# Transformer block on 8 cores: the last GELU unit split into VectorE steps and a Tanh among the exponents, and turned blocks ahead of the values on SyncE's queue

### What does this kernel compute?

```
xn  = layernorm(x)                                # x: 32 x 256 x 128
q   = xn @ wq.T + bq                              # also keys and values
qh  = q.reshape(16, 32, 256, 8)                   # plain reshape: "heads" are blocks of the batch
a   = softmax(qh @ qh^T / sqrt(128)) @ qh
h   = silu((xn @ w1.T) * s1) * ((xn @ w2.T) * s2) # 128 -> 512
h   = gelu((h @ h1.T) * s_h1)                     # 512 -> 512, exact (erf) form
h   = gelu((h @ h2.T) * s_h2)                     # 512 -> 512
out = x + (a @ wu.T + bu) + (h @ w3.T) * s3       # 512 -> 128
```

### What does the change do?

The last GELU unit (15) is no longer a GELU on ScalarE. VectorE computes x/2 and the inner polynomial of the tanh form in four steps, ScalarE does one Tanh after the fourth exponent, and VectorE makes the result and its two parts in three steps. Unit 15 writes bank 7, not bank 1. TensorE's order becomes: scores of group 0 whole, unit 15, scores of group 1 whole, down(0), groups 2 and 3, down(1) after the weighted values of group 1. On VectorE the third turned block and the flag come earlier. On SyncE's queue the first two turned blocks go ahead of the values' 16 transfers.

```diff
     def hidden_bank(n):
-        return bank[:, (4 + n) % 6]
+        return bank[:, 7] if n == 2 * UNITS - 1 else bank[:, (4 + n) % 6]
...
+            for s in range(TILES):
+                move_turned(s)
             for u in range(TILES):
                 move_values(u)
-            for s in range(SUBS):
+            for s in range(TILES, SUBS):
                 move_turned(s)
...
             def hidden_low(n):
...
-                if n == 2 * UNITS - 1:
+                if n == 2 * UNITS - 2:
                     dve.wait_ge(sem["gelu_done"], n + 1)
                     nc.vector.tensor_copy(high, hidden_bank(n)).then_inc(sem["last_high_done"], 1)
...
+            def late_argument():
+                half_x, inner = o_tok[:, 0], o_tok[:, 1]
+                at = 4 * KB - 1
+                dve.wait_ge(sem["hidden_done"], 2 * UNITS)
+                nc.vector.tensor_scalar(half_x, hidden_bank(2 * UNITS - 1), scales[:, at:at + 1], 0.5, ALU.mult, ALU.mult).then_inc(sem["late_steps"], 1)
+                dve.wait_ge(sem["late_steps"], 1)
+                nc.vector.tensor_tensor(inner, half_x, half_x, ALU.mult).then_inc(sem["late_steps"], 1)
+                dve.wait_ge(sem["late_steps"], 2)
+                nc.vector.tensor_scalar(inner, inner, 4 * GELU_CUBE, 1.0, ALU.mult, ALU.add).then_inc(sem["late_steps"], 1)
+                dve.wait_ge(sem["late_steps"], 3)
+                nc.vector.tensor_tensor(inner, inner, half_x, ALU.mult).then_inc(sem["late_steps"], 1)
+
+            def late_parts():
...
+                dve.wait_ge(sem["late_tanh"], 1)
+                nc.vector.scalar_tensor_tensor(out=inner, in0=inner, scalar=1.0, in1=half_x, op0=ALU.add, op1=ALU.mult).then_inc(sem["late_steps"], 1)
+                dve.wait_ge(sem["late_steps"], 5)
+                nc.vector.tensor_copy(high, inner).then_inc(sem["late_steps"], 1)
+                dve.wait_ge(sem["late_steps"], 6)
+                nc.vector.tensor_tensor(low, inner, high.bitcast(F32), ALU.subtract).then_inc(sem["low_done"], 1)
...
-            for n in range(2 * UNITS):
+            for n in range(2 * UNITS - 1):
...
+                if n == 12:
+                    turn(2)
                 if n == 13:
                     shift()
-                if n == 14:
                     raise_flag()
                 hidden_low(n)
-            turn(2)
+            late_argument()
             add_feed_forward(0)
+            late_parts()
             turn(3)
             add_feed_forward(1)
...
+            def late_tanh():
+                act.wait_ge(sem["late_steps"], 4)
+                nc.scalar.activation(o_tok[:, 1], o_tok[:, 1], ACT.Tanh, scale=2 * GELU_SLOPE).then_inc(sem["late_tanh"], 1)
...
             for n in range(GROUPS):
                 for half in range(2):
                     exponents(n, half)
+                if n == 1:
+                    late_tanh()
...
-                if n == 13:
                     flip_worst()
-            pe.wait_ge(sem["low_done"], 12)
-            scores(0, (0,))
+            pe.wait_ge(sem["low_done"], 14)
+            scores(0, (0, 1))
             hidden(2 * UNITS - 1)
-            pe.wait_ge(sem["low_done"], 14)
-            scores(0, (1,))
+            pe.wait_ge(sem["low_done"], 15)
+            pe.wait_ge(sem["exp_done"], 1)
+            scores(1, (0, 1))
             down(0)
-            pe.wait_ge(sem["low_done"], 16)
-            scores(1, (0,))
-            pe.wait_ge(sem["exp_done"], 1)
-            scores(1, (1,))
-            down(1)
             for n in range(2, GROUPS):
...
                 weighted_values(n - 2)
                 if h == 0 and s >= 2:
                     flip_outputs(s - 2)
+                if n == HALVES + 1:
+                    down(1)
```

More of the change, by code:

```diff
@@ L26 @@
 EPS = 1e-5
+GELU_CUBE = 0.044715
+GELU_SLOPE = float(np.sqrt(2.0 / np.pi))
 SCORE_SCALE = 1.0 / float(np.sqrt(EMB))
@@ L341, in hidden_low @@
                 nc.vector.tensor_tensor(low, hidden_bank(n), high.bitcast(F32), ALU.subtract).then_inc(sem["low_done"], 1)
+            def late_argument():
[10 more added lines that the diff above has]
+            def late_parts():
+                half_x, inner = o_tok[:, 0], o_tok[:, 1]
+                high, low = up_hi[:, TILES - 1, KB - 1], up_lo[:, TILES - 1, KB - 1]
+                dve.wait_ge(sem["late_tanh"], 1)
[4 more added lines that the diff above has]
+                nc.vector.tensor_tensor(low, inner, high.bitcast(F32), ALU.subtract).then_inc(sem["low_done"], 1)
             def judge_weights(n):
@@ L611, in _ @@
             xn_whole(0)
-            for n in range(2 * UNITS):
+            for n in range(2 * UNITS - 1):
                 gelu(n)
-                if n < 2 * UNITS - 1:
+                if n < 2 * UNITS - 2:
                     hidden_high(n)
@@ L690, in hidden @@
                     pe.wait_ge(sem["gated"], 6 + n // 2)
+                elif n == 2 * UNITS - 1:
+                    pe.wait_ge(sem["flag_ready"], 1)
                 else:
@@ L713, in down @@
                 else:
-                    pe.wait_ge(sem["flag_ready"], 1)
+                    pe.wait_ge(sem["late_steps"], 1)
                 for i in range(KB):
@@ L1092 @@
         "q_product q_added q_high_done q_low_done turned moved0 moved1 moved2 moved3 ones_set squared largest_done largest_flipped peak_done peak_spread shift_ready "
-        "weights_judged up_done silu_done gated gated_high_done gated_high_pool gated_low_done gated_low_pool hidden_done gelu_done high_done last_high_done low_done down_done ff_added "
+        "weights_judged up_done silu_done gated gated_high_done gated_high_pool gated_low_done gated_low_pool hidden_done gelu_done high_done last_high_done low_done late_steps late_tanh down_done ff_added "
         "v_spread v_moved0 v_moved1 scores_done exp_done pv_done o_turned o_inverted o_normed o_flipped o_copied projected attention_added tail_copied tail_added "
```

### What does the profiler show before the change?

The page is one execution under the profiler, slowest core; times in us unless marked ns, Lnnn a source line. Parts: engine busy times, 40 slices in busy tenths (PEclk is TensorE's granted clock), DMA queues, the critical chain, the costliest instruction groups (busy, mean ns, idle before and its releaser), DMA issues.

```text
span 92.1 us, 1728 instructions; the slowest of 8 cores (90.9 to 92.1 us)
## 1 busy us (share of the span) xinstructions
PE 81.7 (89%) x630; PEld 55.0 (60%) x630; DVE 64.7 (70%) x139; ACT 70.7 (77%) x100; POOL 23.7 (26%) x34
## 2 busy tenths in 40 slices
PE   3965999989999999999999989789999995989950
PEld 3733887558888888877767665345453543545430
DVE  2379697999678799999444798158798886162730
ACT  6016479999985997765564999999999997999330
POOL 1042679994007899900000000000000000000000
PEclk9999999999999999999999999999999999999995
DMA  2969999300000005545690005500504235400102
GB/s 52 216 131 331 292 334 340 133 0 0 7 0 0 0 6 49 48 38 49 113 384 7 0 0 228 228 0 0 235 25 203 91 143 192 150 0 11 60 14 57
DMA packets 12428, 9.60 MB, mean 104 GB/s; under 512 B 8832, under 2 KB 9984, under 8 KB 12160
## 3 DMA queue, kind: packets, MB, share of 16 engines
q1 hardware_dynamic: 12416, 9.45, 34.9%
HBM read 4.20 MB, written 0.52 MB: 51 GB/s over the span
## 4 chain that ended last, share of the span: by engine, by line
PE 46%; ACT 31%; issue 8%; DMA 7%; DVE 4%; SPq 1%; POOL 0%; ACTq 0%
PE bank L704 31%; ACT probs L576 27%; DMA raw<-in_weights 7%; PE bank L680 4%; DVE up_lo L329 2%; PE bank L718 2%; PE bank L748 2%; PE bank L661 2%; DVE hf L322 2%; ACT probs L540 2%; ACT L505 1%; PE bank L770 1%; PE bank L794 1%; PE bank L650 1%; PE bank L789 0%
## 5 line engine op out<-in xcount | busy, mean ns | idle before, releaser
L576 ACT ACTIVATE probs<-bank,shift 128x1024 f32<-128x1024 f32 x32 | 32.4, 1155 | 0.8 <-PE bank L748 0.7
L770 PE MATMUL bank<-probs,hf 128*32 128x256 f32 x256 | 17.2, 385 | 0.1
L558 ACT ACTIVATE bank<-bank,small 128x512 f32<-128x512 f32 x16 | 10.6, 660 | 7.0 <-PE bank L704 7.0
L704 PE MATMUL bank<-up_hi,w_hi 128*128 128x512 f32 x32 | 13.0, 406 | 0.3 <-DVE up_lo L329 0.3
L704 PE MATMUL bank<-mid_hi,w_hi 128*128 128x512 f32 x32 | 12.9, 403 | 0.0
L704 PE MATMUL bank<-up_lo,w_hi 128*128 128x512 f32 x32 | 12.5, 391 | 0.0
L704 PE MATMUL bank<-mid_lo,w_hi 128*128 128x512 f32 x32 | 12.5, 390 | 0.0
L770 PEld LDWEIGHTS bank<-probs,hf 128*32 128x32 f32 x256 | 6.9, 109 | 5.2 <-ACT probs L576 0.6
L396 DVE STREAM_TRANSPOSE rows<-q_parts 128x256 f32<-128x256 f32 x16 | 9.3, 664 | 0.0
L341 DVE TENSOR_TENSOR up_lo<-bank,up_hi 128x512 fp32r<-128x512 f32 x8 | 5.4, 681 | 3.4 <-ACT up_hi L567 3.3
L404 DVE STREAM_TRANSPOSE o_tok<-bank 128x512 f32<-128x512 f32 x8 | 5.7, 708 | 3.0 <-PE bank L770 3.0
(11 more groups left out here) (85 smaller groups left out, 132.3 us busy)
## 6 DMA issues: line engine op xcount, KB each, us to landing
raw<-in_weights SPq DMA_DIRECT2D x2, 1024.0 KB, 10.1
mid_hi<-rows SPq DMA_DIRECT2D x4, 512.0 KB, 3.1
xn_hi<-rows SPq DMA_DIRECT2D x2, 512.0 KB, 3.3
xn_lo<-rows SPq DMA_DIRECT2D x2, 512.0 KB, 3.3
rows<-in_x SPq DMA_DIRECT2D x2, 256.0 KB, 4.0
raw<-in_weights SPq DMA_DIRECT2D x2, 256.0 KB, 9.1
y_sum<-in_xT SPq DMA_DIRECT2D x1, 512.0 KB, 9.4
hf<-v_flat SPq DMA_DIRECT2D x16, 32.0 KB, 2.5
```

Source lines behind the costliest of these rows:

```text
L558: nc.scalar.activation(hidden_bank(n), hidden_bank(n), ACT.Gelu, scale=scales[:, (2 + layer) * KB + b:(2 + layer) * KB + b + 1]).then_inc( ...
L576: nc.scalar.activation(probs[:, n % E_RING, half].rearrange("p g m -> p (g m)"), score_slot(2 * n + half).rearrange("p g n -> p (g n)"), A ...
L704: last = nc.tensor.matmul(hidden_bank(n), w_hi[:, at + i * HID:at + i * HID + P], h[:, u, i], start=(i == 0 and part == 0), stop=(i == KB ...
L770: last = nc.tensor.matmul(out, weighted(s, h, c, g), probs[:, n % E_RING, g // 2, g % 2, c * POS:(c + 1) * POS], start=(c == 0), stop=(c = ...
```

### How long did it take before?

| | |
|---|---|
| measured | 93.73 us (93.43 to 93.78) |
| profiled execution: its own time | 94.0 us |
| its span, slowest core (all cores) | 92.1 us (90.9 to 92.1) |
| TensorE matmul busy | 81.7 us, 89% |
| ScalarE busy | 70.7 us, 77% |
| VectorE busy | 64.7 us, 70% |
| the 32 exponents (L576) | 32.4 us busy, 0.8 us idle before them |
| chain of waits that ended last | TensorE 46%, ScalarE 31%, issue 8%, DMA 7% |
| granted TensorE clock by core | 0.990 to 1.000 |

### Faster or slower?

The edit cost 1.4% of the run time.

The changed kernel took 95.04 us (median of 4 runs, 94.52 to 95.89) against 93.75 us (93.43 to 93.93) for the kernel before on the same chip: 1.0137 times as long, with a 95% interval of 1.0095 to 1.0179. It is slower by 1.3 us.

The account below looks back on a forecast made before the run. ScalarE's 32 back-to-back exponents were taken to bound the kernel. Earlier start -2.4, Tanh +0.6, down(1) gap +1.15 and flip gap +0.5 summed to -0.15 us, or 93.6, leaned to 93.5 us; range 92.4 to 94.7.

Parts of the forecast that it names:

- Exponents start 2.4 us earlier: Start of ScalarE's exponents: Exp's table loads behind the 15th GELU, not the 16th, so they start near 50.2 us.
- Tanh costs 0.6 us and shares Exp's table: Among ScalarE's exponents: one added 128x512 Tanh takes about 0.6 us; VectorE's four steps ahead of it finish in time.
- The last product with w3, down(1), between two groups of scores opens a gap of 1.15 us: TensorE between scores 3 and 4: 2.04 us of work makes scores 4 ready at 60.1; ScalarE wants them at 58.95.
- The feed-forward addition, the first turn of outputs and TensorE's flip of them behind it open another 0.5 us: After down(1): these steps follow it, and scores 5 stand behind the flip in TensorE's order, adding 0.5 us.
- Sum -0.15 us, leaned to 93.5: Whole kernel: terms total -0.15 us, or 93.6; leaned to 93.5 because the gaps may be partly hidden.
- Only what moves the exponents' start, or opens a gap among them, moves the end: ScalarE from 52.60 to about 85.8 us: 32 exponents run back to back, one per 1.0 us, and set the end.
- The slower side was to come from two more table loads: Among the exponents: if Tanh does not share Exp's table, two more 1.28 us loads give 96.1 us; slower: 0.23.
- The new order of the first transfers costs nothing: SyncE's queue: turned blocks ahead of the values cost nothing; neither is waited for then, values needed only near 55 us.

### Why was the prediction wrong?

**The cause of the outcome.** The kernel became 1.3 us slower (95.04 against 93.75 us) because ScalarE waited for turned blocks, which carry keys and queries, that landed about 2 us late in the new schedule: in its profile the fifth block on six of eight cores (0.87 to 1.06 us of waiting) and the seventh on all eight (0.55 to 1.28 us). In the old schedule only the seventh was waited for, 0.4 to 0.7 us on six cores. What makes them late are 16 KB instruction packets that share the DMA engines: one that comes while a block's packets are moving can hold back the last of its sixteen parts. They belong to TensorE's instruction stream, as instructions added on TensorE alone moved them. The cause was shown from both sides: with TensorE's stream 56 instructions further on, and the exponents' schedule the same, the kernel took 93.07 us; with the blocks made one step earlier and the packets left alone, 92.76 us. The kernel before with its blocks made one step earlier took 93.14 us, so the change without such waits measured 0.4 us faster, an amount hardly clear of noise.

Point by point (core 6 is the slowest core of the changed kernel's profiled execution):

- *Exponents start 2.4 us earlier, because the load of Exp's table follows the 15th GELU and not the 16th.* Right; by the cores' medians 2.7 us (52.3 to 49.6), of which about 0.2 is a GELU that itself came earlier (48.07 to 47.89 on the slowest cores).
- *Tanh costs 0.6 us and shares Exp's table.* Right in kind, slightly large: from its start to the next exponent 0.52 us, with no load between. The Trainium skill lists tanh with exp in one table set (ScalarE: Activation LUTs, section Table sets: the hidden batching unit); by that, the trace agrees.
- *The last product with w3, down(1), between two groups of scores opens a gap of 1.15 us.* Right: 1.12 to 1.16 on every core.
- *The feed-forward addition, the first turn of outputs and TensorE's flip of them behind it open another 0.5 us.* Too large: 0.29 us.
- *Sum -0.15 us, leaned to 93.5.* The front part did better than that: on the slowest cores -2.62 + 0.52 + 1.16 + 0.29 = -0.65 us, and the time was lost behind it. With the turned blocks one step earlier in both kernels, and no wait on them left, the change measured -0.4 us (92.76 against 93.14); there the changed kernel had 0.25 us more of the flip's gap, so an estimate of -0.65 us like for like, with the noise said above.
- *Only what moves the exponents' start, or opens a gap among them, moves the end; the gaps counted end with the tenth exponent.* Here is the step that failed. The first half holds, but waits of later scores for their turned blocks were put at nothing, without a reason. In the kernel before, the seventh block was already late (5.1 us to landing, the maximum, beside a median of 3.1) and cost 0.68 us of idle ScalarE at 77 us on the slowest core. The change moved the later groups of scores 0.5 us earlier on the slowest cores (0.6 by the cores' medians) against blocks issued at nearly the same time (the fifth at 63.67 us on the slowest core of before, at 63.57 on that of after), so there was less time to spare, and the fifth block, which had landed 3.6 us after its issue, now took 4.9 to 5.1 us on six cores. On four of these the instruction packet came 0.2 to 0.3 us sooner after the issue than in the kernel before; on cores 4 and 6 it came as far behind the issue as before (3.05 and 3.06 us). But on all six it now went ahead of the small packet that ends the block's last part, where in the kernel before it had gone 0.01 us behind it. On core 6 the new waits were 1.05 and 1.28 us, against 0.68 before, and after the second, TensorE, idle for 1.8 us, ran at a granted clock of 0.50 for 3.4 us, which cost ScalarE 0.95 us more. -0.65 + 1.05 + 1.28 + 0.95 - 0.68 = +1.95 us, and the slowest spans differ by 2.0 (92.1 and 94.1).
- *The slower side was to come from two more table loads.* It did not happen. The way to a slower kernel was one that the forecast did not hold at all.
- *The new order of the first transfers costs nothing.* Right: alone in the kernel before it measured 93.76 us against 93.81.

The lower clock is only part of it: in two of four executions of the changed kernel the mean clock of the slowest core shows no such fall (1.000 and 0.992), and the times were 94.52 and 94.99 us, still 0.8 and 1.2 us above the kernel before.

What stays open: what sets the place of a packet (in the 62-to-66 us stretch it came 3 to 4 us earlier on two of eight cores of the changed kernel), why it delays some landings and not others that it meets as closely, and why a packet of 0.93 us delays a landing by 1.7 to 2.5 us. That the clock fell because of an idle stretch was not tested by itself. In the traces it fell 1.9 us after TensorE had stood idle for 1.8 us, and during or just after an idle stretch of 2.9 to 3.2 us where waiting instructions had been put ahead of the hidden layers. But one execution of the kernel before with its blocks one step earlier, whose profile has no wait for a block, also had a core at a mean clock of 0.979, and took 94.78 us.

### What carries over to other kernels?

Read time to landing by its maximum, not only its median: a transfer of 3.1 us that sometimes takes 5.1 is a 2 us risk for every schedule that gives it no slack, and a change that makes the consumers earlier spends that slack. Moving the producers one step ahead (here three lines on VectorE: 92.76 us with the change, 93.14 without it) bought it back in both kernels: blocks still landed up to 5.2 us after their issue, and none of the 16 profiled cores waited for one. A sum for a changed schedule has to run to the end of the loop, naming for each later step which producer has how much time left, and not stop where the new instructions stop.

### What did the runs show of the hardware?

- Beside the turned blocks, instruction packets of 16 KB ran 0.88 to 1.8 us each on a core's DMA engines. 56 instructions more on TensorE ahead of them moved one from 65.6-66.6 us (62.7 and 62.8 on two cores) to 60.4-61.0 us. A transfer over 16 engines is as late as its last part, so one such packet delayed 512 KB by 0.5 to 2.5 us, and at times not at all; no block without one starting 1.2 to 3.15 us after its issue took over 3.73 us.
- Instructions on TensorE that only wait for a semaphore already reached are not free: 32 of them took 3.3 us, 0.1 us each.
- TensorE's granted clock fell to 0.50 inside two kernels. On one core of the changed kernel it fell at 80.1 us, for 3.4 us, after TensorE had stood idle for 1.8 us; idle stretches of 1.05 to 1.60 us at the same place on the other seven cores were followed by no fall. With 48 waiting instructions put ahead of the hidden layers it fell on all eight cores at 9.1 to 11.1 us, for 3.4 us on five and 6.8 us on three, around an idle stretch of 2.9 to 3.2 us. With the 14 warm-up matmuls made 28 of half the columns, the clock was at the upper level from 4.4 to 7.1 us on, by core, and stayed there until 89 us, much as with the 14 (4.7 to 7.6 us in the changed kernel).
